# A bias folded out of the matmuls, softplus inside the scan, narrower attention products, and table loads issued by hand

## The edit

- Layer 0, front: ScalarE stores the step-size products (shifted by one token, with their bias) as they come; softplus of chunk 0 alone is finished before the scan. For the other chunks its three ScalarE passes stand in the scan of the chunk before, at states 2 to 7, and its one VectorE instruction after scans 14 and 20. The convolution's buffer is doubled, the diagonals are made chunk by chunk, and the last convolution stands behind the scan's branch.
- Units: 16 instead of 24 come before the scan and 22 instead of 14 inside it. The C rows go out in two parts, and the scan's first six units are transferred ahead of its loop.
- Layer 1: GpSimd adds the output bias to h; the one-row matmul is gone.
- Layer 2: each tile of queries takes 192 keys, not 256; the part of the probabilities that is left over is filled once by GpSimd.
- Layer 3: the value product has 64 columns for a sequence, not 128, into one bank for a chunk, and one copy spreads them.
- ScalarE's function tables are loaded by instructions at fixed points of its stream, not ahead of the first use.

```diff
-EARLY = 24
-UNIT_K = {5 + 5 * i: i for i in range(14)}
+FRONT_UNITS = [2, 2, 2, 1, 1]
+EARLY = 16
+UNIT_K = {4 + 33 * i // 10: i for i in range(22)}
...
 # sync
-                if i == PAIRS + 1:
-                    sp.wait_ge(sem("par_kept"), CHUNKS)
-                    sp.dma_start(c_rows, pc[DT_RANK:DT_RANK + N_STATE, :]).then_inc(sem("c_stored"), 16)
+                if i == 2 * PSLOTS - 1:
+                    sp.wait_ge(sem("par_kept"), 1)
+                    sp.dma_start(c_rows[:, 0:CHUNK_END[0]], pc[DT_RANK:DT_RANK + N_STATE, 0:CHUNK_END[0]]).then_inc(
+                        sem("c_stored"), 16)
...
+            for i in range(EARLY, EARLY + PSLOTS):
+                load_unit(i)
+            sp.wait_ge(sem("par_kept"), CHUNKS)
+            sp.dma_start(c_rows[:, CHUNK_END[0]:], pc[DT_RANK:DT_RANK + N_STATE, CHUNK_END[0]:]).then_inc(sem("c_stored"), 16)
...
-                if CRING <= k < CRING + PSLOTS:
-                    load_unit(EARLY + k - CRING)
...
 # tensor
-                        if bias is not None:
-                            mm = pe.matmul(cols, ones[0:1, :], bias, start=False, stop=True)
...
-                    k0 = max(i - 1, 0) * P
-                    mm = product(dst[:, (i % 2) * 2 * P:(i % 2 + 1) * 2 * P], lambda k: qk[:, k, i * P:(i + 1) * P],
-                                 lambda k: xn[:, k, k0:k0 + 2 * P], HALVES)
+                    k0 = (i - 1) * P + BACK if i else 0
+                    c0 = (i % 2) * 2 * P + (BACK if i else P)
+                    mm = product(dst[:, c0:(i % 2 + 1) * 2 * P], lambda k: qk[:, k, i * P:(i + 1) * P],
+                                 lambda k: xn[:, k, k0:(i + 1) * P], HALVES)
...
+                dst = A.wait_free(pe, ("v3", c))
+                for i in range(CHUNK_BATCHES[c]):
+                    b = CHUNK_B0[c] + i
+                    mm = product(dst[0:SEQ, i * VN:(i + 1) * VN], lambda k: xn[:, k, b * SEQ:(b + 1) * SEQ],
+                                 lambda k: wv3[:, k, :], HALVES)
...
 # scalar
+            act.preload_act_table_set("natural_log_exp_and_others")
...
-            def split_dt(c):
+            def keep_dt(c):
                 for m in range(HALVES):
...
-                    act.activation(dtx[:, m, chunk(c)], v, ACT.Abs, bias=dtb[:, m:m + 1])
-                    act.activation(dt_pos[:, m, chunk(c)], v, ACT.Relu, bias=dtb[:, m:m + 1]).then_inc(sem("dt_relu"), 1)
+                    act.activation(to[:, :, 1:SEQ], v[:, :, 0:SEQ - 1], ACT.Identity, bias=dtb[:, m:m + 1])
+                    act.activation(to[:, :, 0:1], v[:, :, 0:1], ACT.Identity, bias=dtb[:, m:m + 1]).then_inc(sem("dt_kept"), 1)
...
+            act.preload_act_table_set("natural_log_exp_and_others")
+            for m in range(HALVES):
+                soft_exp(0, m)
+                soft_ln(0, m)
...
             for k in range(CHUNKS * N_STATE):
...
+                if k == 1:
+                    keep_comp(0)
                 if k == KEEP_K:
                     keep_comp(1)
+                if c + 1 < CHUNKS and 2 <= n < 8:
+                    (soft_abs, soft_exp, soft_ln)[(n - 2) % 3](c + 1, (n - 2) // 3)
...
+            act.preload_act_table_set("silu_and_others")
...
 # vector
+            def step_sizes(c, m):
+                n = ntok(c)
+                dve.wait_ge(sem("dt_ln"), 2 * c + m + 1)
+                d = dtx[:, m, chunk(c)]
+                dve.scalar_tensor_tensor(d, d, 0.0, soft[:, m, 0:n], ALU.max, ALU.add).then_inc(sem("dt_ready"), 1)
...
             def scans(general):
-                step_sizes()
+                conv0_(CHUNKS - 1)
+                diagonals(CHUNKS - 2)
+                diagonals(CHUNKS - 1)
+                last_steps()
+                edges()
+                for m in range(HALVES):
+                    step_sizes(0, m)
                 for g in range(NG):
                     c, i = divmod(g, 2 * N_STATE)
                     scan(g, general)
+                    if c + 1 < CHUNKS and i in (14, 20):
+                        step_sizes(c + 1, (14, 20).index(i))
...
-                    dve.wait_ge(sem("h_x"), 2 * len(GROUPS))
+                    dve.wait_ge(sem("h_biased"), len(GROUPS))
                     add_h(L1A, "out1", c - 1)
...
 # gpsimd
+            for g, (t0, t1) in enumerate(GROUPS):
+                pool.wait_ge(sem("h_x"), len(GROUPS) + g + 1)
+                pool.tensor_tensor(h[:, t0:t1], h[:, t0:t1], ob1[:].unsqueeze(1).to_broadcast([P, t1 - t0, D]),
+                                   ALU.add).then_inc(sem("h_biased"), 1)
...
+            wait_all(pool, L2A)
+            pool.memset(pr[:, :, 0:BACK], 0.0)
+            pool.memset(pr[:, 0, BACK:P], NEG).then_inc(sem("pr_edged"), 1)
```

More of the change, by code:

```diff
@@ L85 @@
 XR = 4
+BACK = 64
+KEYS = 2 * P - BACK
+assert all(i * P % SEQ <= P - BACK for i in range(TILES))
 EPS_LN = 1e-5
@@ L600, in build @@
         plan_dense(1, L2F)
-        V3 = [(CHUNK_BATCHES[c] + 3) // 4 for c in range(CHUNKS)]
-        V30 = [sum(V3[:c]) for c in range(CHUNKS + 1)]
         def plan_qkv3(c):
             A.plan(("k3", c), (sem("k3_kept"), c + 1))
-            for j in range(V3[c]):
-                A.plan(("v3", c, j), (sem("v3_kept"), V30[c] + j + 1))
+            A.plan(("v3", c), (sem("v3_kept"), c + 1))
             step("kv3", c)
@@ L696, in _ @@
             load(vec1[:], "vec1", "rest_loaded")
-            load(ob1[:], "ob1", "rest_loaded")
+            sp.dma_start(ob1[:], t["ob1"].to_broadcast([P, D])).then_inc(sem("rest_loaded"), 16)
             def load_unit(i):
@@ L857, in hT, with into_h @@
                 tr.then_inc(sem("hT_done"), 1)
-            def into_h(key, w, lhs, c, parts=HALVES, ring=A, bias=None):
+            def into_h(key, w, lhs, c, parts=HALVES, ring=A):
                 for d in DUOS_OF[c]:
@@ L865, in into_h @@
                             mm = pe.matmul(cols, lhs(k, slice(i * P, (i + 1) * P)), w[:, k, :], start=(k == 0),
-                                           stop=(k == parts - 1 and bias is None))
-                        if bias is not None:
-                            mm = pe.matmul(cols, ones[0:1, :], bias, start=False, stop=True)
+                                           stop=(k == parts - 1))
                     mm.then_inc(sem("to_h"), 1)
@@ L926, in yacc @@
                     dst = B.wait_free(pe, ("yacc", c, m)) if n == 0 else B.at(("yacc", c, m))
-                    if k == 0 and m == 0:
-                        pe.wait_ge(sem("diag_ready"), 1)
+                    if c == 0:
+                        pe.wait_ge(sem("diag_ready"), diag_chunk[HALVES * n + m] + 1)
                     pe.wait_ge(sem("y_part"), g + 1)
-                    pe.matmul(dst[:, 0:ntok(c)], diag[:, m, n, :], ym[:, g % YRING, 0:ntok(c)], start=(n == 0),
+                    pe.matmul(dst[:, 0:ntok(c)], diag(m, n), ym[:, g % YRING, 0:ntok(c)], start=(n == 0),
                               stop=(n == N_STATE - 1)).then_inc(sem("y_added"), 1)
@@ L1050, in out1 @@
                 pe.wait_ge(sem("y1_gated"), 2 * c + 2)
[L1051 removed]
+                into_h("out1", wout1, lambda k, cols: gs[:, k, cols], c)
             def comp(p, kt):
@@ L1134, in o2 @@
                 for i in DUO_TILES[d]:
-                    keys = [i - 1, i] if i else [0]
-                    for k, at in enumerate(keys):
+                    for k in range(0 if i else 1, 2):
                         mm = pe.matmul(dst[:, (i % 2) * D:(i % 2 + 1) * D], pT[:, d % 2, i % 2, k * P:(k + 1) * P],
-                                       v2[:, at, :], start=(k == 0), stop=(at == i))
+                                       v2[:, i - 1 + k, :], start=(k == 0 or i == 0), stop=(k == 1))
                 mm.then_inc(sem("to_h"), 1)
@@ L1158, in kv3 @@
                         HALVES).then_inc(sem("k3_done"), 1)
[L1159 to L1165, removed]
+                dst = A.wait_free(pe, ("v3", c))
[3 more added lines that the diff above has]
+                                 lambda k: wv3[:, k, :], HALVES)
+                mm.then_inc(sem("v3_done"), 1)
             def q3_(c):
@@ L1277, in _, with soft_abs, soft_exp, soft_ln @@
             ln(L0A)
-            def split_dt(c):
+            def keep_dt(c):
                 for m in range(HALVES):
-                    v = F.at(("dt", c, m))[:, 0:ntok(c)]
+                    v, to = seqs(F.at(("dt", c, m))[:, 0:ntok(c)]), seqs(dtx[:, m, chunk(c)])
                     act.wait_ge(sem("dt_done"), 2 * c + m + 1)
-                    act.activation(dtx[:, m, chunk(c)], v, ACT.Abs, bias=dtb[:, m:m + 1])
-                    act.activation(dt_pos[:, m, chunk(c)], v, ACT.Relu, bias=dtb[:, m:m + 1]).then_inc(sem("dt_relu"), 1)
[L1286 to L1290, removed]
+                    act.activation(to[:, :, 1:SEQ], v[:, :, 0:SEQ - 1], ACT.Identity, bias=dtb[:, m:m + 1])
+                    act.activation(to[:, :, 0:1], v[:, :, 0:1], ACT.Identity, bias=dtb[:, m:m + 1]).then_inc(sem("dt_kept"), 1)
+            def soft_abs(c, m):
```

(74 more changed lines are left out.)

90 lines of the change are left out of this document (48 added, 42 removed).

## The program it belongs to

```python
# layer 0 mixer: a selective scan with 16 states for each feature
dt = softplus(dt_unproj @ W_dt.T + b_dt)
A_tilde = exp(dt[..., None] * A)            # decay of each state
h = A_tilde[t-1] * h + B_tilde[t-1] * u[t-1]
y_gated = (einsum("bln,blen->ble", C_proj, h) + u * D) * silu(z)
# layer 1 mixer: gated scan, then an output product with a bias
h = h + (y @ out_w + out_b)
# layer 1 feed-forward: its weights are composed from 32 chosen pairs of low-rank units
W1 = einsum("k,kir,kro->io", w, A_sel, B_sel)
# layer 2 mixer: causal attention inside one sequence of 68 tokens
attn = softmax(where(causal, q @ k.T, -inf) * scale)
# layer 3 mixer: 16 query heads on 4 key and value heads of 16 features
out = softmax(Q @ K.T * scale) @ V
```

## The kernel as it stood

| what | before |
|---|---|
| time, median of three (lowest to highest) | 1577.53 us (1575.48 to 1577.55) |
| the profiled execution: its time, its span | 1577.7 us, 1575.9 us |
| TensorE matmul busy | 1489.7 us, 95% of the span |
| VectorE busy | 773.4 us, 49% |
| ScalarE busy | 499.5 us, 32% |
| GpSimd busy | 457.2 us, 29% |

### Its profile

One profiled execution on the slowest core, in us unless ns is written; L12 is line 12 of the kernel. 1 busy time (PEld: TensorE's weight loads), 2 busy tenths in 40 slices (PEclk: granted clock), 3 DMA queues, 4 the chain that ended last, 5 costly groups with the idle time before them and its releaser, 6 DMA issues.

```text
span 1575.9 us, 22011 instructions
## 1 busy us (share of the span) xinstructions
PE 1489.7 (95%) x7842; PEld 1077.1 (68%) x7842; DVE 773.4 (49%) x1686; ACT 499.5 (32%) x991; POOL 457.2 (29%) x454
## 2 busy tenths in 40 slices
PE   6999998987999999999999999999999999898898
PEld 5533345566999999999997555577885445666664
DVE  3768999974111111111115676102477555878842
ACT  1366545534111111122212631321330003655421
POOL 1456877831111111111115000000211001533355
PEclk9999999999999999999999998999999999999999
DMA  6326454537257465220403000200100002000024
GB/s 197 107 79 165 139 122 109 121 106 268 104 180 276 163 224 206 102 108 28 181 17 120 1 0 0 104 0 0 54 0 1 1 1 81 1 1 18 25 68 157
DMA packets 56706, 143.27 MB, mean 91 GB/s; under 512 B 9587, under 2 KB 35332, under 8 KB 49668
## 3 DMA queue, kind: packets, MB, share of 16 engines
q1 hardware_dynamic: 50020, 125.98, 25.0%
q0 software_dynamic: 5760, 15.74, 3.1%
q10 hardware_dynamic: 816, 0.14, 0.0%
HBM read 204.21 MB, written 16.26 MB: 140 GB/s over the span
## 4 chain that ended last, share of the span: by engine, by line
PE 65%; DVE 13%; ACT 3%; issue 2%; POOL 2%; DMA 2%; SPq 0%; POOLq 0%; DVEq 0%
PE psum L833 42%; PE psum L1148 8%; PE psum L865 6%; DVE work L1893 2%; PE psum L930 2%; DVE work L2034 2%; PE psum L843 2%; DVE work L2033 1%; POOL y_rows L2199 1%; DVE bst L1556 1%; DVE work L2042 1%; DVE sq L1589 1%; PE psum L868 1%; PE psum L1188 1%; PE psum L1179 1%
## 5 line engine op out<-in xcount | busy, mean ns | idle before, releaser
L833 PE MATMUL psum<-work 128*128 128x128 f32 (+3 forms) x3400 | 471.3, 300 | 12.0 <-DMA tokb<-in_tokb 10.0
L833 PEld LDWEIGHTS psum<-work 128*128 128x128 f32 x3400 | 441.4, 193 | 29.3 <-DMA tokb<-in_tokb 10.0
L1961 DVE TENSOR_TENSOR work<-sq,psum 128x512 f32<-128x512 f32 x82 | 56.5, 689 | 393.0 <-PE psum L833 393.0
L2086 POOL TENSOR_TENSOR rs<-rs,power 128x4 f32<-128x4 f32 (+3 forms) x40 | 44.7, 1119 | 440.4 <-DVE rs L1563 434.1
L2122 POOL TENSOR_TENSOR work<-work,w_late 128x408 f32<-128x408 f32 (+1 forms) x160 | 160.8, 1043 | 36.1 <-DVE work L1893 25.3
L1893 DVE TENSOR_TENSOR_SCAN work<-psum,work 128x414 f32<-128x414 f32 (+1 forms) x160 | 157.2, 1053 | 7.5 <-ACT psum L1351 6.6
L930 PE MATMUL psum<-work,xn 128*128 128x408 f32 (+1 forms) x320 | 142.6, 569 | 11.4 <-DVE work L1911 5.7
L1148 PE MATMUL psum<-w_late,xn 128*128 128x512 f32 x352 | 151.9, 592 | 0.0
L2142 POOL DMA_INDIRECT y_rows<-sq,row_of x41 | 40.4, 986 | 359.7 <-ACT sq L1243 359.7
L1351 ACT ACTIVATE psum<-work,a_neg 128x408 f32<-128x408 f32 (+1 forms) x160 | 100.0, 626 | 82.1 <-DVE work L1893 82.1
L1148 PEld LDWEIGHTS psum<-w_late,xn 128*128 128x128 f32 x352 | 66.6, 190 | 81.8 <-issue 76.1
(11 more groups left out here) (284 smaller groups left out, 2007.0 us busy)
## 6 DMA issues: line engine op xcount, KB each, us to landing
work<-in_W SPq DMA_DIRECT2D x123, 1024.0 KB
w_attn<-in_unit SPq DMA_DIRECT2D x96, 192.0 KB, 3.0
w_late<-c_rows SPq DMA_DIRECT2D x48, 204.0 KB, 3.2
w_late<-c_rows SPq DMA_DIRECT2D x32, 238.0 KB, 3.7
work<-y_rows SPq DMA_DIRECT2D x11, 512.0 KB, 6.5
work<-in_unit SPq DMA_DIRECT2D x22, 192.0 KB, 5.0
x_rows<-work SPq DMA_DIRECT2D x8, 512.0 KB, 3.1
w_late<-in_we SPq DMA_DIRECT2D x2, 2048.0 KB, 8.2
```

The costliest lines, as they stand in the source:

```text
L833: mm = pe.matmul(dst, lhs(k), rhs(k), start=(k == 0), stop=(k == parts - 1))
L1961: dve.tensor_tensor(hm[:, j % 2, 4 * q:4 * q + 4, :].rearrange("p k n -> p (k n)"), sa[:, i % 2], A.at(("e3", j, q)), ALU.mult).then_inc(s ...
```

## Measured

The kernel now needs 1.8% less time.

The changed kernel takes 1547.45 us (median of four executions, 1547.14 to 1550.34); the kernel before took 1576.51 us beside it (1573.87 to 1577.55). The ratio is 0.9822, 95% interval 0.9804 to 0.984: about 29 us, or 1.8%, faster.

A forecast was written before the change was run, and what follows sets the result against it. Each stretch had its own limit: VectorE inside the scan, TensorE in layer 1. Savings of 5 (scan and front, net), 12 (bias), 3.5 (layer 2), 2 (layer 3) and 3 (table loads) sum to 25.5 us, so 1552 us, range 1540 to 1563.

The forecast's parts named there:

- The front: Layer 0 ahead of the first scan: only chunk 0 must be ready, so the scan starts 16 to 18 us earlier, say 17.
- The step that failed: Layer 0 before the scan: the 19.6 us after the last step-size product hold diagonals, table loads, exponentials, logarithms and twenty additions.
- adds a little: Layer 0 before the scan: one unit fewer ahead of the last step-size product gives a small extra gain, not sized.
- Inside the scan: Layer 0's scan, limited by VectorE: moved-in work costs at most 7 us plus 5 us of waiting; TensorE's eight units should fit.
- The 7 us for VectorE's eight instructions: Layer 0's scan: eight step-size passes move in, at 892 ns for that kind of instruction, costing at most 7 us.
- The 5 us of waiting for ScalarE's 24 passes: Layer 0's scan: ScalarE has little slack beside each scan, so its 24 added passes make VectorE wait an estimated 5 us.
- The bias: Layer 1's output, paced by TensorE: dropping the bias matmul saves 13 us, counted as 12 because VectorE runs close behind.
- The 1.15 us of the last five tiles: Layer 1's output: the bias matmul's cost per tile in the last five tiles, against 0.62 us in some 12 others.
- GpSimd adds the bias long before: Layer 1: GpSimd's bias addition comes long ahead of the output products; no cost was counted for it.
- Layer 2: Query products: a third of a pair's 24 lose a quarter of their columns, 0.43 us, nine times: 3.5 us saved.
- Layer 3: Layer 3's narrower values give about 2 us.
- Table loads: ScalarE's function table loads, issued ahead of waits, give about 3 us.

## Afterwards

### Why the prediction was right in sum and wrong in its parts

The change makes the kernel about 29 us faster, and 25.5 us were forecast (1552 us, measured 1547.45). The main cause is twofold. TensorE no longer runs a one-row bias matmul for each tile of layer 1: that mixer's stretch fell from 116.86 to 101.85 us, and with that matmul alone put back it took 118.07 us and the kernel 1560.66 us. And softplus of four chunks and eight weight units left the front of layer 0's scan: its mixer ended 14.2 us earlier (320.95 us after the start, not 335.13). With the eight units ahead of the scan again, and the transfers of the next six inside its loop, 13.1 us of this were lost and the kernel took 1562.89 us.

- **The front, forecast 17 us, measured 19.5 us: the size held, the reason only in part.** The step that failed took the 19.6 us before the first scan for work of softplus and the diagonals, so that an earlier first scan is the gain, and said that one unit fewer ahead of the last product "adds a little". With all of the new softplus but the old units the first scan did start 15.2 us earlier than before the change, but layer 0's mixer ended only 1.0 us earlier; with the new units but softplus of all chunks ahead of the scan, 9.5 us earlier (325.60 against 335.13); with both, 14.2 us. GpSimd scales the early units and waits for their transfers, and only then multiplies for the scan: with the old units it began at 126.61 us, and the fourth scan waited 9.85 us for it. Softplus alone ran in the shadow of that queue. A step missing from the sum was the early transfer of six units: put back into the loop alone, layer 0's mixer ended 6.7 us later (327.69 against 320.95). The run with the old units had these transfers in the loop too, so the units' own share is not separated from theirs; and the smaller parts (diagonals chunk by chunk, the last convolution behind the branch, the C rows in two parts) were not put back alone.
- **Inside the scan, 12 us of loss forecast, 5.3 us measured.** The 7 us for VectorE's eight instructions were nearly right (5.8 us at 723 ns). The 5 us of waiting for ScalarE's 24 passes did not come: idle time ahead of the scans was 6.6 us, against 7.5 before. Eight more units fitted into TensorE's time there, as forecast: GpSimd waited 7.9 us for TensorE's sums, against 5.9 before.
- **The bias, 12 us forecast: 15.0 us gained, 3.7 us paid.** That TensorE sets the pace was right, but the terms were mis-sized. The matmul was put at its own 0.62 us a tile, and a tile's step fell by 0.82 us (1.68 to 0.86). The 1.15 us of the last five tiles is the same matmul at the lower clock (granted 0.55 from 970 to 985 us), not a property of these tiles. The mean granted clock of this mixer rose from 0.93 to 0.97; by that some 5 us of the 15.0 are the clock, an estimate (0.07 of 116.86 us less 0.03 of 101.85 us). They go with the matmul: the five kernels that have no such matmul and add the bias at the same place took 101.1 to 101.9 us here. "GpSimd adds the bias long before" was right about time and missed the cost: while GpSimd adds, VectorE's four normalizing instructions take 5.46 us instead of 1.38.
- **Layer 2, 3.5 us forecast, nothing kept.** Nine times 0.43 us is 3.9 us, not 3.5. The pairs do run 0.43 us shorter (4.75 against 5.18 us), and up to the last query product the mixer is 1.8 us shorter. But GpSimd's new fills hold VectorE ahead of it and behind it (there five instructions take 6.60 us, 4.87 before), and from the feed-forward to the experts the change lost 1.7 us. With additions and fills after the normalizations the kernel took 1542.71 us, and the mixer's stretch lost 5.7 us at its end: more than the change had added, as the kernel before was held there too.
- **Layer 3, 2 us forecast, 7.0 us measured, in part by luck.** The product stages of the last three chunks took 5.84 us each instead of 6.93, so 3.3 us there are the narrower product. The first chunk's stage gave another 3.3 us, of which some 1.9 us depend on the clock (6.82 us at a granted 1.00, 8.72 us in a kernel with 0.90 over the 20 us from there on, both with 64 columns). Over the whole mixer, six kernels with the 64-column product took 186.81 to 192.24 us, and the two with 128 columns 193.79 and 193.63 us; the changed kernel has the shortest. At a mean granted clock of 0.96 on both sides the gain was some 2 to 4 us, so the term was near the mark or somewhat small, and the rest is the clock.
- **Table loads, 3 us forecast.** Where nothing else changed, from layer 0's last normalization to the experts' output, 0.4 us was gained. What they save in the front is inside the 19.5 us and was not taken apart; no run put them back.

The total came out close by luck in part: a loss that did not come (6.7 us inside the scan) and a clock that fell well in layer 3 met holds of VectorE by GpSimd that were not forecast.

### What to carry to other kernels

Before crediting a stretch to the work that fills it, ask what else would have held its end: here the old softplus cost little as long as GpSimd's in-order stream was still busy with units, and only both changes together paid 14 us there. Work moved to an idle engine is not free when that engine shares a path with a busy one; put it beside work that does not use the path. And a total that changes by a few microseconds has to be read stretch by stretch: with only softplus put back the profiled span was 8.0 us longer, of which 4.7 us had arisen by the end of the part whose code differed.

### What the runs showed of the hardware

A VectorE `tensor_scalar` from and to SBUF that began while GpSimd ran an addition or a fill lasted until that instruction ended. In the changed kernel two of them took 2.45 and 2.43 us beside additions of about 2.4 us each (0.41 us alone), and one took 5.31 us beside two fills in a row, of 1.78 and 3.27 us. GpSimd's short power instructions did not hold it: two took 0.41 us each beside one of 0.87 us on 128x2 elements. The convolution's `scalar_tensor_tensor`, with two inputs in SBUF, was held by the additions too: three took 8.08 us instead of 2.17. The scans, with one input in PSUM and one in SBUF, kept 1.05 us beside GpSimd's 160 multiplications. The Trainium skill, "SBUF — State Buffer", section "Who interferes with whom", describes this: VectorE's second pair of SBUF ports is GpSimd's only pair, taken as a lock for a whole instruction, needed by VectorE in its two-port modes, which `tensor_scalar` can enter, and for a second SBUF input against a GpSimd instruction that reads SBUF; with at most one SBUF input outside those modes there is no contention. The trace agrees for the additions, the fills and the scans; beside the power instruction it shows no hold.

The order of the PSUM banks, too, showed far from where it was changed. With one bank for a chunk instead of two in layer 3's values, TensorE's first transposes of layer 3's routed blocks waited 1.06 us for a bank that VectorE still read, and the end of the kernel took 67.8 us instead of 66.5; with two banks put back it took 66.6, and in all six kernels with one bank 67.7 to 67.8.
